# Splitting the weight buffer of the first expert layer into four, one for each product of a tile

### What is the reference?

```python
scores = xf @ gate_w.T
probs = jax.nn.softmax(scores.astype(jnp.float32), axis=-1)
_, idx = jax.lax.top_k(probs + gate_b, TOP_K)
...
def expert_step(y, params):
    W1, B1, W2, B2, W3, B3, c = params
    h = jax.nn.silu(xf @ W1.T + B1) * (xf @ W3.T + B3)
    out = h @ W2.T + B2
    return (y + c[:, None] * out, None)
y, _ = jax.lax.scan(expert_step, y0, (w1, b1, w2, b2, w3, b3, cw.T))
z = jax.nn.silu(xf @ ws1.T + bs1) * (xf @ ws3.T + bs3) @ ws2.T + bs2
return (y + z).reshape(shape)
```

### What was edited?

W becomes four buffers: UP_0 and UP_1 hold the up and gate weights of all experts for k = 0 and 1 (stride 352), DOWN_0 and DOWN_1 the down weights for the two parts of the hidden width (stride 256). The offset of both up products is now e * 352, of both down products e * 256. The weights are laid out to match on the host and loaded by 16 DMAs, each with one buffer's part of four experts; the down loads bring 96 and 81 rows rather than 128.

```diff
+            LOADED = 4
...
-                W = sbuf(ctx, "W", [P, E, WIDTH0])
+                UPW = [sbuf(ctx, f"UP_{k}", [P, E, 2 * HID]) for k in range(KD)]
+                DOWNW = [sbuf(ctx, f"DOWN_{c}", [P, E, D]) for c in range(2)]
...
-                        for e in range(E):
-                            sp.dma_start(W[:, e, :], A["f0_w"][e]).then_inc(w_in, 16)
+                        for e in range(0, E, LOADED):
+                            for k in range(KD):
+                                sp.dma_start(UPW[k][:, e:e + LOADED, :], A["f0_up"][k, :, e:e + LOADED, :]).then_inc(w_in, 16)
+                            for c, rows in enumerate((CUT, HID + 1 - CUT)):
+                                sp.dma_start(DOWNW[c][0:rows, e:e + LOADED, :], A["f0_down"][c, 0:rows, e:e + LOADED, :]).then_inc(w_in, 16)
...
-                        flat = W[:, :, :].rearrange("p e n -> p (e n)")
+                        up_flat = [w[:, :, :].rearrange("p e n -> p (e n)") for w in UPW]
+                        down_flat = [w[:, :, :].rearrange("p e n -> p (e n)") for w in DOWNW]
...
-                                    last = pe.matmul(GU[:, n % 2, 0:2 * HID], XTB[:, i % 2, k * P:(k + 1) * P], flat[:, bass.ds(e * WIDTH0 + k * 2 * HID, 2 * HID)], start=k == 0, stop=k == KD - 1)
+                                    last = pe.matmul(GU[:, n % 2, 0:2 * HID], XTB[:, i % 2, k * P:(k + 1) * P], up_flat[k][:, bass.ds(e * (2 * HID), 2 * HID)], start=k == 0, stop=k == KD - 1)
...
-                                    w = flat[0:rows, bass.ds(e * WIDTH0 + UP0 + j * D, D)]
+                                    w = down_flat[j][0:rows, bass.ds(e * D, D)]
...
-                        pe.wait_ge(w_in, 16 * E)
+                        pe.wait_ge(w_in, 16 * 4 * E // LOADED)
...
-    return each, shared
+    up_parts = each[:, :, :UP0].reshape(E0, P, KD, -1).transpose(2, 1, 0, 3)
+    down_parts = each[:, :, UP0:].reshape(E0, P, 2, D).transpose(2, 1, 0, 3)
+    return up_parts, down_parts, shared
```

More of the change, by code:

```diff
@@ L2590, in layout @@
     f0 = {k[7:]: v for k, v in i.items() if k.startswith("L0_ffn_")}
-    a["f0_w"], a["f0_shared"] = expert_weights(f0)
+    a["f0_up"], a["f0_down"], a["f0_shared"] = expert_weights(f0)
     a["f0_bias"] = np.broadcast_to(np.concatenate([f0["b1"], f0["b3"]], 1).reshape(1, -1), (P, E0 * 2 * HID0))
```

### Where does the old version spend its time?

The page is one execution under the profiler, slowest core; times in us unless marked ns, Lnnn a source line. Parts: engine busy times, 40 slices in busy tenths (PEclk is TensorE's granted clock), DMA queues, the critical chain, the costliest instruction groups (busy, mean ns, idle before and its releaser), DMA issues. The chain is left out here.

```text
span 1086.9 us, 14057 instructions
## 1 busy us (share of the span) xinstructions
PE 907.1 (83%) x4445; PEld 693.2 (64%) x4445; DVE 611.0 (56%) x1096; ACT 338.6 (31%) x601; POOL 441.6 (41%) x329
## 2 busy tenths in 40 slices
PE   2999999696699999999679848778267879899996
PEld 2787887594566666667569838556155655556564
DVE  5567767547533344442678797685778552222221
ACT  2343442412033333343334223433133331112121
POOL 2576675103168788773312110632363205022222
PEclk9999999797699999999879969699669989899999
DMA  6412110008735534656320010000100086222210
GB/s 242 160 42 81 43 41 1 1 2 304 287 69 86 83 72 82 148 71 190 115 78 1 1 35 1 1 1 1 44 1 1 1 340 259 74 40 44 38 32 10
DMA packets 38287, 84.77 MB, mean 78 GB/s; under 512 B 9693, under 2 KB 27485, under 8 KB 35582
## 3 DMA queue, kind: packets, MB, share of 16 engines
q1 hardware_dynamic: 22046, 64.63, 16.8%
q0 software_dynamic: 16176, 19.31, 10.8%
HBM read 71.23 MB, written 20.68 MB: 85 GB/s over the span
## 5 line engine op out<-in xcount | busy, mean ns | idle before, releaser
L2359 PE MATMUL ffn_GU<-ffn_W,ffn_XTB 128*128 x252 | 91.3, 485 | 2.8 <-DVE ffn_XTB L2268 1.9
L1662 POOL DMA_INDIRECT out_x<-ffn_YB,ffn_XB x23 | 35.8, 1557 | 122.0 <-DVE ffn_YB L1791 115.3
L1842 PE MATMUL ffn_GU<-ffn_W,ffn_XTB 128*128 x184 | 85.0, 605 | 0.2 <-issue 0.2
L2252 DVE TENSOR_TENSOR ffn_GB<-ffn_GU,ffn_BIAS 128x352 f32<-128x352 f32 x63 | 33.0, 524 | 89.7 <-PE ffn_GU L2359 77.7
L2068 POOL DMA_INDIRECT kept_MARKED<-scratch_rows,kept_IDX x63 | 62.4, 991 | 50.6 <-DMA scratch_rows<-ffn_WEIGHT 31.3
L2359 PEld LDWEIGHTS ffn_GU<-ffn_W,ffn_XTB 128*128 128x128 f32 x252 | 43.7, 191 | 35.6 <-issue 21.5
L1869 PE MATMUL ffn_DN<-ffn_W,ffn_HT 128*128 (+1 forms) x248 | 60.6, 389 | 5.2 <-ACT ffn_HT L1687 5.2
L2390 PE MATMUL ffn_DN<-ffn_W,ffn_HT 96*128 x252 | 64.8, 379 | 0.0
L1780 DVE COPY ffn_XTB<-ffn_XP 128x256 f32<-128x256 f32 x23 | 9.8, 425 | 87.6 <-PE ffn_XP L1851 87.6
L2108 ACT ACTIVATE ffn_HG<-ffn_GB 128x176 f32<-128x176 f32 x63 | 22.0, 350 | 116.7 <-DVE ffn_GB L2252 79.1
L1235 POOL TENSOR_TENSOR attn_E<-attn_E,attn_SM 128x1024 f32<-128x1024 f32 x16 | 30.5, 1904 | 63.5 <-DVE attn_SM L1269 63.5
(11 more groups left out here) (486 smaller groups left out, 2525.0 us busy)
## 6 DMA issues: line engine op xcount, KB each, us to landing
ffn_W<-in_f_w SPq DMA_DIRECT2D x9, 1536.0 KB, 6.5
ffn_W<-in_f_w SPq DMA_DIRECT2D x16, 608.0 KB, 17.8
attn_W<-in_L_pairs SPq DMA_DIRECT2D x8, 1088.0 KB, 5.0
scratch_rows<-in_rows_empty SPq DMA_DIRECT2D x1, 2967.0 KB, 14.6
ffn_XB<-scratch_rows SPq DMA_DIRECT2D x23, 129.0 KB, 2.0
ffn_BIAS<-in_f_bias SPq DMA_DIRECT2D x1, 2816.0 KB, 14.0
kept_STAGE<-in_f_w SPq DMA_DIRECT2D x1, 2048.0 KB, 8.4
kept_STAGE<-in_L_pairs SPq DMA_DIRECT2D x2, 768.0 KB, 6.5
```

Source lines behind the costliest of these rows:

```text
L1662: pool.indirect_dma_start(out[:, :], bass.IndirectOffsetOnAxis(ap=XB[:, i % NB, D:D + 1].bitcast(I32), axis=0), YB[:, i % 3, :], None, bou ...
L1842: last = pe.matmul(GU[:, m, :], x, weights(e, k * 2 * HID3 + m * HID3, HID3), start=k == 0, stop=k == KD - 1)
L2252: dve.tensor_tensor(GB[:, n % 2, :], GU[:, n % 2, 0:2 * HID], BIAS[:, bass.ds(e * (2 * HID), 2 * HID)], ALU.add).then_inc(biased, 1)
L2359: last = pe.matmul(GU[:, n % 2, 0:2 * HID], XTB[:, i % 2, k * P:(k + 1) * P], flat[:, bass.ds(e * WIDTH0 + k * 2 * HID, 2 * HID)], start=k ...
```

### What were the times without the change?

| | before |
|---|---|
| median of 3 runs | 1089.13 us (1083.12 to 1091.8) |
| profiled execution, its own time | 1088.74 us |
| its span | 1086.9 us |
| TensorE busy | 907.1 us, 83% |
| VectorE / ScalarE / GpSimd busy | 611.0 / 338.6 / 441.6 us |
| mean granted clock of TensorE | 0.914 |

### What was predicted before the run?

TensorE was taken to bound the tile loop, its queue setting a small part of each tile. 5.8 us of queue time plus about 1 us from lighter loads made 7 us, so 1082 us, range 1073 to 1090 us.

### Did it help?

Change in run time: +0.52%.

| | before | after |
|---|---|---|
| median of 30 runs each | 1086.22 us (1079.23 to 1091.96) | 1092.18 us (1084.37 to 1101.29) |
| ratio after / before, 95% interval | | 1.0052 (1.0031 to 1.0074) |
| profiled execution's span | 1086.9 us | 1095.3 us |
| mean granted clock of TensorE | 0.914 | 0.913 |

The change makes the kernel slower by about 0.5%. The ratio and its interval leave out the slowest runs of the kernel after, those above 1100 us, which were in a slower state of the chip.

The account below looks back on a forecast made before the run.

Parts of the forecast that it names:

- The loads carry 13% less: Weight loads ahead of the router's results: 96 and 81 rows instead of 128 release the first gather earlier, gaining about 1 us.
- 126 fewer register instructions: TensorE's queue in the tile loop: one register instruction per pair of products, 126 fewer at 46 ns, 5.8 us.
- The 5.8 us count as nearly whole: Up products' loads start 0.34 us late, so TensorE's queue is behind; the saving counts nearly whole, up to twice that.
- The other side: Rival: loads land later than 17.8 us, delaying the first gather; register work was hidden; about 1094 us, no separate chance.

### Why was the prediction wrong?

The prediction was 1082 us, 7 us below the 1089.13 us known then; the kernel became 6.0 us slower by the medians of 30 runs, ratio 1.0052.

**Main cause of the outcome.** The down weights are loaded with 96 and 81 rows instead of 128. Nine of the 16 DMA engines finish the weights 5 to 10 us after the other seven, as a load of 81 rows is dealt out to nine engines only (9.2 weight packets are under way at a time at the end, 16.4 before), and all packets take longer. The router's results wait behind them in the same queue, the first gather of rows waits for the results, and the loop on TensorE starts 10.6 us later (307.5 against 296.9 us). With 128 rows put back and all else kept, the kernel took 1084.48 us, a ratio of 0.9991 (0.9965 to 1.0017) to the kernel before. With both down loads at 96 rows the engines finish together and the loop starts at 297.8 us, about 299.3 us if its weights had started as late as in the changed kernel; so most of the delay is the 81 rows. With each load reading one contiguous block in DRAM the delay stayed (first up product at 308.8 us), and so it did with the up products at a constant address (305.1 us): three executions with a load of 81 rows started the loop at 305.1 to 308.8 us, three without at 296.9 to 298.6 us.

The load of an engine can be estimated from the mean packet times. Before, each of the 16 carried 16 x 8 = 128 packets of 191 ns, 24.4 us. After, with eight loads of 128 rows, four of 96 and four of 81, seven engines carry 64 x 294 + 24 x 258 ns = 25.0 us; nine engines carry 36 packets of 258 ns more, 9.3 us, together 34.3 us. The first packets of the results of the two groups lie 7 us apart in the trace (289 and 296 us), the last ones 10 us (291 and 301 us).

**The loads carry 13% less, which adds about 1 us of gain.** This term has the wrong sign, and it is the step that failed for the outcome: the loop started 10.6 us later. It took bytes for time. The bytes did fall (9.96 to 8.67 MB), but a load ends with its fullest engine, and the row count decides how rows are dealt out. While all engines were busy the rate fell too, from 409 to 328 GB/s at first (262 to 278 us) and from 412 to 258 GB/s behind that.

**126 fewer register instructions, 5.8 us of queue time.** Wrong in the count: 63 on each of the two lines became shorter, 46 to 32 ns, and none went. That is 126 x 14 ns = 1.8 us of queue time, worth nothing measurable: with the loads of 128 rows put back the kernel was level with the one before.

**The 5.8 us count as nearly whole, as a queue that starts a load 0.34 us late has fallen behind by all that stood before it.** Wrong, and this is the step that failed for the gain: the loop took 200.67 us before and 200.70 us after. The queue had not fallen behind: in 52 of the 57 cases on record its wait for the turned rows is over only when VectorE's copy of them ends (its record starts 0.04 us later). So VectorE, with slack by its busy share (80.3 of 195 us), stands in the path of every such tile (up products, bias addition, copy, up products). Only what comes after that wait counts, one register instruction and the load. The change touched the instruction behind that load. With both register instructions of the up products gone a tile fell from 2.69 to 2.57 us, so the exposed one would have been worth about 0.12 us x 63 = 7.6 us of TensorE's time, of which the next stage saw only some 2 us, since GpSimd then ended the stage.

**The other side: pieces of four experts and uneven 81 rows spread badly over the DMA engines and hold up the first gather, and the register work was hidden all along; about 1094 us.** That is what happened in the main, with 1092.18 us. The 81 rows did it, the pieces of four experts didn't, and of the register work one instruction a tile was not hidden, but the change left that one alone. The prediction named this course of events, yet let its range end at 1090 us, below this rival's 1094 us, and booked the loads as a gain.

**What became of the delay.** Of the 10.6 us at the loop's start 8.4 remain at the end of the profiled execution. The delay was still 9.8 us when TensorE began the second layer's attention (546.36 against 556.20 us), and 8.4 us at the first sum of the block behind it (625.1 against 633.5 us). Over that stretch the granted clock was 0.96 after and 0.93 before, so the 1.4 us by which the delay shrinks there go with the clock of the two executions. From the loop's first up product to the end of the span it took 790.0 us before, 787.8 us after, and 788.7 to 789.3 us in the four other executions: the delay is passed on nearly whole. Why the medians differ by 6.0 us only, and the profiled executions by 8.4 us, isn't settled; there is one trace of each, and the loads alone vary (36.4, 35.4 and 32.4 us in three executions with the uneven rows).

### What carries over to other kernels?

A saved instruction is worth something only where its engine would otherwise have started: find, in the queue's own records, which instructions stand between the last wait and the first load, and count those alone. Look also at what ended that wait: an idle time put down to issue can hide a wait for another engine. A load with fewer rows is not a shorter load: ask how its rows divide over the 16 DMA engines, and look at what stands behind it in the same queue, since that lands with the slowest engine. When two changes come in one diff, as a layout and its loads do here, price the loads by themselves.

### What did the runs show of the hardware?

- Loads of 81 rows among loads of 128 and 96: seven engines done by 291 us, nine from 296 us on, with 9.2 packets under way at a time in between and 448 and 576 of 1024 packets behind them. With both down loads at 96 rows there was no such split. The rule of the Trainium skill (DMA: Bandwidth & Descriptors, section "Why a DMA increments its semaphore by 16 and not by 1") gives nine engines for 81 rows, and the trace agrees.
- Loads of 96 rows among those of 128 lengthen the packets, even with all engines evenly filled: 5632 bytes took 238 ns instead of 219, 4096 bytes 253 ns instead of 163, and the rate was 333 GB/s instead of 412 (one execution of each). That engines then write to the same part of SBUF is an argument and wasn't shown by itself. The Trainium skill, SBUF — State Buffer, section "Door 1: The DMA port swizzle", has the write ports follow from the partition numbers, eight partitions to each of 16 ports; no run here shows the ports.
- An address offset shared by two matmuls on different buffers still costs a register instruction each; the second is 32 ns instead of 46.
- GpSimd's queue had a DRAIN record of 5.36 us at the end of the stage, before and after alike. Before, it was over at 495.09 us and ScalarE ended the stage at 497.30 us. With the up products at a constant address it was over at 502.77 us, ScalarE at 498.95 us, and it ended the stage.
